# Reciprocal roots of both layers' norms by Newton iterations on VectorE instead of a power on GpSimd

**Profile.** The page is one execution under the profiler, slowest core; times in us unless marked ns, Lnnn a source line. Parts: engine busy times, 40 slices in busy tenths (PEclk is TensorE's granted clock), DMA queues, the critical chain, the costliest instruction groups (busy, mean ns, idle before and its releaser), DMA issues. The chain is left out here.

```text
span 1829.1 us, 20183 instructions
## 1 busy us (share of the span) xinstructions
PE 1541.3 (84%) x6412; PEld 1066.4 (58%) x6412; DVE 965.8 (53%) x2341; ACT 409.7 (22%) x978; POOL 791.3 (43%) x867
## 2 busy tenths in 40 slices
PE   3469776799999999999999667989799699798775
PEld 2466454577676677667655325667567466576342
DVE  5699786877876786786562313331422423423321
ACT  2300322232232132232110002123232232232201
POOL 3310375665653554455000007546564564665300
PEclk9589898899999999999989898989999999999885
DMA  6152598564565656557412239646464453554400
GB/s 208 26 186 78 176 333 264 139 188 126 142 183 158 197 153 190 160 164 181 119 48 86 76 110 389 221 120 194 119 183 137 138 167 104 166 159 140 82 12 12
DMA packets 107038, 275.99 MB, mean 151 GB/s; under 512 B 23406, under 2 KB 29611, under 8 KB 106708
## 3 DMA queue, kind: packets, MB, share of 16 engines
q0 software_dynamic: 60576, 194.55, 37.0%
q1 hardware_dynamic: 42559, 75.25, 12.2%
q10 hardware_dynamic: 3806, 5.01, 0.8%
HBM read 252.33 MB, written 22.41 MB: 150 GB/s over the span
## 5 line engine op out<-in xcount | busy, mean ns | idle before, releaser
L1708 POOL DMA_INDIRECT arena<-rel_rows,arena x352 | 346.2, 983 | 207.5 <-issue 80.7
L1927 PE MATMUL PSA<-arena,ROWS 128*128 128x256 f32 x1408 | 358.6, 406 | 83.4 <-issue 44.0
L1458 PE MATMUL PSA<-RES,ROWS 128*128 128x260 f32 x1268 | 325.9, 402 | 60.6 <-DVE RES L1239 58.9
L1927 PEld LDWEIGHTS PSA<-arena,ROWS 128*128 128x128 f32 x1408 | 275.2, 202 | 171.5 <-issue 105.2
L1218 POOL DMA_INDIRECT RES<-h_rows,arena x308 | 301.3, 978 | 148.5 <-PE PSA L1458 78.4
L1458 PEld LDWEIGHTS PSA<-RES,ROWS 128*128 128x128 f32 x1268 | 245.6, 199 | 129.1 <-issue 74.8
L1724 DVE TENSOR_SCALAR ROWS<-iota_f,arena 128x128 f32<-128x128 f32 x352 | 98.6, 300 | 276.2 <-PE PSA L1927 257.8
L1239 DVE TENSOR_TENSOR RES<-RES,PSA 128x520 f32<-128x520 f32 x317 | 217.2, 685 | 6.8 <-DMA RES<-h_rows,arena 6.7
L1876 ACT COPY X<-PSA 128x256 f32 x176 | 65.5, 372 | 447.9 <-PE PSA L1927 447.2
L1412 ACT COPY ACC<-PSA 128x260 f32 x176 | 66.0, 375 | 397.3 <-PE PSA L1458 392.0
L1057 POOL TENSOR_TENSOR sd<-mv,eps 128x2 f32<-128x2 f32 x45 | 8.7, 194 | 327.5 <-DVEq L1051 327.4
(11 more groups left out here) (362 smaller groups left out, 1662.0 us busy)
## 6 DMA issues: line engine op xcount, KB each, us to landing
ROWS<-in_L_gnn_rel_W SPq DMA_DIRECT2D x10, 1024.0 KB, 7.7
arena<-in_L_gnn_rel_W SPq DMA_DIRECT2D x10, 1024.0 KB, 7.7
rel_rows<-arena SPq DMA_DIRECT2D x40, 250.0 KB
arena<-qt SPq DMA_DIRECT2D x16, 585.0 KB
arena<-rel_rows,arena POOLq DMA_INDIRECT x352, 3.7
RES<-h_rows,arena POOLq DMA_INDIRECT x317, 3.8
arena<-in_L_ffn_W SPq DMA_DIRECT2D x16, 256.0 KB, 4.7
arena<-in_L_ffn_W SPq DMA_DIRECT2D x8, 512.0 KB, 9.3
```

Source lines behind the costliest of these rows:

```text
L1458: ins = pe.matmul(PS[q][:, 0:AW // 2], OH[:, s % UNIT, :], G[s % SLOTS][:, q * (AW // 2):(q + 1) * (AW // 2)], start=False, stop=False, sk ...
L1708: pool.indirect_dma_start(G[:, s % SLOTS2, :], None, m.rel_rows, bass.IndirectOffsetOnAxis(ap=IDX1[:, s:s + 1], axis=0)).then_inc(m.g_ld[s ...
L1927: ins = pe.matmul(SUM[q], OH[:, s % UNIT, :], G[:, r, q * (D // 2):(q + 1) * (D // 2)], start=False, stop=False, skip_group_check=True)
```

**Old kernel.**

- time, median of 3 runs (lowest to highest): 1825.99 us (1823.84 to 1831.11)
- profiled execution, its own time: 1830.88 us
- profiled execution, its span: 1829.1 us
- PE busy: 1541.3 us, 84%
- DVE busy: 965.8 us, 53%
- POOL busy: 791.3 us, 43%
- ACT busy: 409.7 us, 22%

**Computes.**

```python
def _layernorm(x, axis=-1, eps=1e-05):
    m = jnp.mean(x, axis=axis, keepdims=True)
    v = jnp.var(x, axis=axis, keepdims=True)
    return (x - m) / jnp.sqrt(v + eps)
...
    x = x + _L0_gnn_ref(_layernorm(x, axis=-1), edge_index, edge_type_8, edge_weight, ...)
    x = x + _L0_ffn_ref(_layernorm(x, axis=-1)[None], ...)[0]
    x = x + _L1_gnn_ref(_layernorm(x, axis=-1), edge_index, edge_type_4, ...)
    x = x + _L1_ffn_ref(_layernorm(x, axis=-1)[None], ...)[0]
...
    # in _L1_gnn_ref:
    msg = h_all[src, edge_type]
    agg = jax.ops.segment_sum(msg, dst, num_segments=n)
...
    x1 = layer_norm(x + h, ln1_w, ln1_b)
    f = jax.nn.gelu(x1 @ W1 + b1, approximate=False) @ W2 + b2
    out = layer_norm(x1 + f, ln2_w, ln2_b)
```

**Patch.** Both layers' norms now compute the reciprocal root on VectorE, directly behind the variance: the add of eps, a starting value from integer arithmetic on the bits of the number, and three Newton iterations of three operations each, with a drain behind each operation. GpSimd no longer takes part in these norms, and VectorE no longer waits for it before it applies a norm. The roots of one earlier norm, ahead of the first layer's messages, are left as they were.

```diff
--- before.py
+++ after.py
@@ -1032,7 +1032,8 @@
 
 class Norms:
 
-    def __init__(self, m, tag, low, high, at):
+    def __init__(self, m, tag, low, high, at, newton=False):
+        self.newton = newton
         self.m, self.low, self.high, self.at = m, low, high, at
         self.var_ready, self.rstd_ready = m.sem(tag + "_var_ready"), m.sem(tag + "_rstd_ready")
         self.count = counts(low, high, at)
@@ -1048,18 +1049,33 @@
         dve.drain()
         for j in range(GT):
             dve.bn_aggr(mv[:, j, :], st[:, j, :])
+        dve.drain()
+        _, mv, sd, rstd = self.views(g)
+        dve.tensor_scalar(sd, mv[:, :, 1], EPS, None, ALU.add)
         dve.drain().then_inc(self.var_ready, 1)
+        if self.newton:
+            part = st[:, 0, 0:GT]
+            dve.tensor_scalar(rstd.bitcast(I32), sd.bitcast(I32), 1, None, ALU.arith_shift_right)
+            dve.drain()
+            dve.tensor_scalar(rstd.bitcast(I32), rstd.bitcast(I32), -1.0, float(0x5F3759DF), ALU.mult, ALU.add)
+            dve.drain()
+            for _ in range(3):
+                dve.tensor_tensor(part, rstd, rstd, ALU.mult)
+                dve.drain()
+                dve.scalar_tensor_tensor(part, part, -0.5, sd, ALU.mult, ALU.mult)
+                dve.drain()
+                dve.scalar_tensor_tensor(rstd, part, 1.5, rstd, ALU.add, ALU.mult)
+                dve.drain()
 
     def roots(self, pool, g, k):
 
         _, mv, sd, rstd = self.views(g)
         pool.wait_ge(self.var_ready, self.count[g, k])
-        pool.tensor_tensor(sd, mv[:, :, 1], self.m.eps[:, 0:1].to_broadcast((P, GT)), ALU.add)
-        pool.drain()
         pool.tensor_tensor(rstd, sd, self.m.half[:, 0:GT], ALU.pow).then_inc(self.rstd_ready, 1)
 
     def wait(self, dve, g, k):
-        dve.wait_ge(self.rstd_ready, self.count[g, k])
+        if not self.newton:
+            dve.wait_ge(self.rstd_ready, self.count[g, k])
 
     def apply(self, dve, g, out, x):
         _, mv, _, rstd = self.views(g)
@@ -1152,7 +1168,7 @@
         "conf_ready", "ct_ps", "ct_sb", "h_ps", "h_sb", "o_ps", "o_used", "xr_ready", "xr_ps", "xr_sb", "rel_ps", "rel_used", "spill_dr"))
     rows_dr = [sem(f"f_rows_dr{r}") for r in range(4)]
     wr_ld = [sem(f"f_wr_ld{r}") for r in range(2)]
-    norms = Norms(m, "f", LOW1, HIGH1, ROOTS1)
+    norms = Norms(m, "f", LOW1, HIGH1, ROOTS1, newton=True)
     END = FIRST[-1] + HIGH1 + 1
     CONSTS = len(ROW_NAMES) // 2 + 4
 
@@ -1207,8 +1223,6 @@
                     for j in range(GT):
                         pool.indirect_dma_start(XG[:, j, :], None, t["x"],
                                                 bass.IndirectOffsetOnAxis(ap=NODE[:, g * GT + j:g * GT + j + 1], axis=0)).then_inc(xg_ld, 16)
-                if k in ROOTS1:
-                    norms.roots(pool, g, k)
 
         done = 0
         pool.wait_ge(m.weights_done, H)
@@ -1662,7 +1676,7 @@
         "self_ps", "self_used", "s_ready", "xt_ps", "xt_sb", "h_ps", "h_sb", "o_ps", "o_used"))
     desc_ready, f_in, f_ps, f_sb, n_ps, n_sb, y_ps, y_sb, out_ready, out_dr = (sem("g_" + n) for n in (
         "desc_ready", "f_in", "f_ps", "f_sb", "n_ps", "n_sb", "y_ps", "y_sb", "out_ready", "out_dr"))
-    norms = Norms(m, "g", 0, HIGH2, ROOTS2)
+    norms = Norms(m, "g", 0, HIGH2, ROOTS2, newton=True)
     END = FIRST[-1] + HIGH2 + 1
     landed = [16 * len(range(r, NS, SLOTS)) if r < SLOTS else 0 for r in range(SLOTS2)]
     HALF_ROWS = len(ROW_NAMES) // 2
@@ -1693,8 +1707,6 @@
         def _(pool):
             def pieces(u):
                 for g, k in phase(u):
-                    if k in ROOTS2:
-                        norms.roots(pool, g, k)
                     if k == HIGH2:
                         pool.wait_ge(out_ready, g + 1)
                         for j in range(GT):
```

**Effect.** The edit cost 2.1% of the run time.

The change makes the kernel slower: 1865.32 us (median of 4 runs, 1862.92 to 1866.43) against 1827.14 us before (median of 4 runs), a ratio of 1.0206 with a 95% interval of 1.0182 to 1.0230. The predicted 1786 us and its range of 1758 to 1815 us are missed on the other side. The profiled execution spans 1863.8 us.

A forecast was written before the change was run, and what follows sets the result against it. TensorE was taken to set the time, starved in the second layer by GpSimd's in-order waits at roots. 1826 - 53 (54 returned less 1) + 13 (10 and 3 exposed) = 1786 us, range 1758 to 1815.

The forecast's parts named there:

- how much of the roots hides on VectorE: Both layers: of 130 us new VectorE work, 87 us in the first layer, most hides; 10 us exposed, mainly in early units.
- the final chain: End of the kernel: 3 us of the new VectorE root operations exposed.
- The 1 us: Second layer: longer pauses at each group's first norm take 1 us off the 54 us return.
- GpSimd's roots held up the second layer: Second layer: 54 us return: three stretches about 12 us each, first and last starts of groups 12, higher clock 6.
- The price of one root: VectorE at each root: twelve small operations at 0.24 us, an estimated 2.9 us, 130 us in all.
- The named way to a slower time: Nearly every root: half of 130 us exposed before one-hots and messages, only 25 us back, about 1866 us; slower given 0.08.

**Why the prediction was wrong.**

The main cause: the Newton iterations stand in VectorE's program order in front of the work that TensorE needs next, and over the whole kernel they cost nearly as much time as they take on VectorE. With the nine iteration operations of each root left out and all else as changed, the span was 1774.4 us instead of 1863.8 us, 89.4 us less, for 96 us of operations (45 roots, nine operations, one every 0.24 us). Taking the roots off GpSimd returns 55 us by that run (1774.4 us against 1829.1 us before, with three small operations of each root left on VectorE), less than what the iterations take.

**The step that failed: how much of the roots hides on VectorE.** The forecast took 130 us of new work on VectorE, saw VectorE busy 500 of 790 us in the first layer, and concluded that most would hide: 10 us exposed there, 3 us in the final chain, 1 us in the second layer, 14 us in all. Measured: the first layer's messages took 37.9 us longer and the stretch behind them 10.9 us longer, the end of the kernel 6.6 us longer, and in the second layer's messages the iterations took back 34 of the 55 us (a gain of 20.7 us with them, of 55.0 us without). Together that is some 90 us. The 1 us stood for longer pauses of TensorE at the first norm of each group: its four such pauses in the second layer's messages grew from 14.4 to 27.1 us. The pauses at the other roots there, which the forecast took to go away with VectorE's wait for GpSimd's power, stayed: 33.8 us before, 26.3 us after, and 8.3 us without the iterations. So 3.05 us of operations at each root took the place of a wait of 4.5 us in the mean.

**Why the idle share misled.** The forecast took VectorE's idle share from one window, 300 to 1090 us, as 37%. The first layer's messages ran from 222 to 897 us, and there VectorE was busy 496.5 of 675.4 us, so idle for 26%. This idle time is mostly waiting for TensorE and for ScalarE behind it, at points where VectorE has no lead. VectorE's waits in the first layer's messages before the change (engine, waiting instruction, releaser, us in total, times, longest):

```profile
DVE X L1333 <- PE PSA L1482: 38.9, 18, 2.7
...
DVE ROWS L1236 <- PE PSA L1458: 27.2, 16, 3.1
DVE arena L1256 <- ACTq L1414: 20.2, 4, 7.2
DVE arena L1365 <- PE PSA L1550: 15.6, 10, 2.1
```

and the same waits after it:

```profile
DVE X L1347 <- PE PSA L1496: 31.0, 13, 2.7
DVE ROWS L1250 <- PE PSA L1472: 21.9, 12, 3.1
DVE arena L1270 <- ACTq L1428: 18.1, 4, 7.2
DVE arena L1379 <- PE PSA L1564: 13.3, 9, 2.1
```

The four sum to 101.9 us before and 84.3 us after. In this stage lie 23 of the 45 roots, 70 us of new work at 3.05 us each, and only 17.6 us of it went into these waits. The stage grew by 37.2 us, so some 33 us found room in all; the rest of that is the 7.2 us for which VectorE had waited for GpSimd's roots, and some 9 us less of waits for gathers and of gaps with no releaser. VectorE waits at the end of a group's sums (L1256, up to 7.2 us), then does that group's norms in the steps right behind, and TensorE needs VectorE's next scaled messages in the meantime: the two engines wait for each other in turn. Work added behind such a wait cannot move into it. (This is argued from the order of the operations; no run moves them.) TensorE's waits for VectorE in this stage grew from 50.4 to 73.1 us, and its matmuls, at a granted clock of 0.95 instead of 0.97, took 637.2 us instead of 623.3 us.

**What was right in part: GpSimd's roots held up the second layer.** The forecast put the return at 54 us, mainly from gathers held up at the roots. With Newton confined to the second layer the kernel took 1816.26 us, 0.9929 of before, and the first layer ran as before; without iterations the second layer's messages were 55.0 us shorter. With Newton as changed but GpSimd made to wait for each variance again, the second layer's gain was gone (3.7 us longer than before). So the roots on GpSimd did cost that layer, but less of it was gathers than the forecast thought. Of GpSimd's 327.4 us of waits for variances only 42.4 us lay in the second layer's messages. TensorE's waits in that stage, before, after, and without iterations:

```profile
PE PSA L1927 <- issue: 44.0, 12, 4.6
PE PSA L1927 <- DMA arena<-rel_rows,arena: 16.7, 31, 1.2
```

```profile
PE PSA L1939 <- issue: 53.4, 12, 7.6
PE PSA L1939 <- DMA arena<-rel_rows,arena: 1.4, 5, 0.5
```

```profile
PE PSA L1939 <- issue: 18.4, 4, 5.8
PE PSA L1939 <- ACTq L1890: 8.3, 8, 1.4
PE PSA L1939 <- DMA arena<-rel_rows,arena: 4.9, 8, 1.2
```

The waits for gathers (DMA) fell from 16.7 to 1.4 us. The long waits marked "issue" are the pauses at the roots: each of the twelve before and of the twelve after ends about 0.4 us after VectorE starts the next one-hots, the matrices with which TensorE sums messages. (One more pause before, of 4.1 us, is listed under VectorE.) Before the change eight of the twelve stood behind VectorE's waits for GpSimd's power, which come to 53.4 us at the 12 roots of this stage:

```profile
DVE arena L1067 <- POOL rstd L1059: 24.3, 4, 7.2
...
DVE arena L1074 <- POOL rstd L1059: 15.4, 4, 4.0
DVE ROWS L1074 <- POOL rstd L1059: 13.7, 4, 6.3
```

After it they stand behind 12 x 3.05 = 37 us of operations. What the change returned here, 20.7 us, is thus shorter waits for gathers (15.3 us) and matmuls that took 533.9 us instead of 540.6 us, while the pauses got no shorter (48 us before, 53 us after). Without iterations the pauses come to 27 us, the matmuls take 521.5 us, and 55 us come back. How the 55 us part between free gathers and VectorE's vanished waits is read from these waits; no run separates them.

**The price of one root was right.** One root on VectorE took 3.05 us for a forecast of 2.9 us. Each iteration operation is 0.16 us long on two elements per partition and the next one starts 0.24 us after it; those with three operands, which the forecast took to be slower, are no longer than the others. The Trainium skill (page "VectorE: DVE Perf Modes", section "The TRN2 errata — SBUF-src ops pay a fixed extra latency per instruction") gives (N + 151) cycles at 0.96 GHz for an fp32 add of N elements per partition, measured at N = 512 and 2048; carried to N = 2 that is an estimate of 0.16 us; the trace agrees with 0.16 us for the multiplication of L1063. The same page's "Rules for kernel authors" say to minimize the number of chained VectorE operations; the run with nine fewer per root, 89.4 us shorter, bears that out.

**The named way to a slower time hit the time but not the mix.** The forecast's strongest rival gave 1866 us, near the measured 1865.32 us, by half of the 130 us of new work exposed and only 25 us coming back because gathers were not the limit. That the two agree is in part luck: without the iterations 55 us came back, and the nine iteration operations of each root alone cost 89 us.

**Where nothing overlaps, GpSimd's root was the shorter one.** In the tail of the kernel before, with no gathers being issued, VectorE waited 2.35, 1.36 and 1.48 us for its three roots; the second of them (timeline; in brackets the idle time before the operation and what ended it):

```profile
1776.11 0.71 POOL L1059 TENSOR_TENSOR rstd<-sd,half 128x2 f32<-128x2 f32 x1 [0.31 <-issue]
1776.86 1.42 DVE L1074 SCALAR_TENSOR_TENSOR arena<-arena,mv,ROWS 128x512 f32<-128x512 f32 x2 [1.36 <-POOL rstd L1059]
```

There the change puts 3 us in place of 1.4 us at each of the last two roots. From VectorE's last addition ahead of the two final roots to TensorE's next transposition the kernel took 15.7 us before (1772.47 to 1788.20 us) and 18.9 us after (1802.54 to 1821.43 us).

In the first layer's messages the old root was nearly off the path: VectorE sent the variance out and went on with messages for a unit before it came back for the result, and waited for it only 7.2 us in all. The change brought that latency into VectorE's own order.

Left open: the last few microseconds. Of the 6.6 us behind the second layer's messages 3.2 us lie at the two roots named, 2.0 us in the stretch ahead of them, which holds the third root, and 1.5 us behind TensorE's next transposition, where no root is left. Without iterations the whole stretch was 0.4 us longer than before, but with GpSimd made to wait again it was 3.2 us longer with the same operations; the cause of that difference stays open.

**What to carry to other kernels.**

Before work is moved to an engine because it is idle a third of the time, look at what ends its idle time: idle time that ends with the other engine's result is little slack, and work put behind it can come at nearly its full price, here 89 of 96 us over the whole kernel and about three quarters in the first layer's messages. Work that takes the place of a wait at the same point brings back only the difference: in the second layer 37 us of operations took the place of 53 us of waits, and TensorE's pauses got no shorter. Moving a latency from a helper engine that works beside into the main engine's own order also loses the unit of overlap that hid it in the first layer. When one change frees one engine and loads another, price the two separately: here 55 us came back and some 90 us were paid, and with Newton in the second layer alone the kernel was 0.7% faster than before.

**What the runs showed of the hardware that was not expected.**

GpSimd's add and power on 128x2 took 0.2 and 0.7 us at all times, but the gap between them (a drain) was 2.3 us in the mean (92.1 us in 40 waits, up to 10.5 us). At the last three roots, where no gathers were being issued, it was 1.29, 0.31 and 0.45 us; what sets it is not shown. Behind a pause of 3.60 us TensorE's granted clock was 0.70 over the next 4 us, a mix of its levels of 1.2 and 2.4 GHz, while behind a pause of 1.02 us in the same place, without iterations, it was 1.00. Behind another pause of 3.22 us, with Newton in the second layer only, it was 1.00 as well, so the length of the pause alone does not settle the clock behind it.
